# Last source tile with the high halves of the features in rows 0 to 63 and the low halves in rows 64 to 127, its edge counts stored twice

**Profiler page.** How to read it: one execution, slowest core, us unless ns; L and a number is a source line. 1 busy time by engine, 2 the same in 40 slices (tenths; PEclk the granted TensorE clock), 3 DMA queues, 4 the chain that set the end, 5 groups by cost and what they waited for, 6 DMA issues and landing times.

```text
span 2916.6 us, 40191 instructions
## 1 busy us (share of the span) xinstructions
PE 2404.2 (82%) x14486; PEld 1802.4 (62%) x14486; DVE 1066.9 (37%) x2860; ACT 450.7 (15%) x1226; POOL 874.0 (30%) x627
## 2 busy tenths in 40 slices
PE   5285555842859999999997888999999994999997
PEld 2151113531547776677774457888888884888886
DVE  7688885502321011112115745112210577111111
ACT  0030000000015000004104822000110002222221
POOL 6888887787830000000002310000000000233332
PEclk6595556975979999999998979999999997999999
DMA  9922226925460999960243000444344434577666
GB/s 339 298 1 0 0 1 201 294 12 169 67 188 0 227 275 246 194 200 0 75 157 113 1 1 1 137 145 136 124 136 149 153 119 139 168 206 213 208 190 175
DMA packets 297786, 397.77 MB, mean 136 GB/s; under 512 B 177974, under 2 KB 241229, under 8 KB 297611
## 3 DMA queue, kind: packets, MB, share of 16 engines
q1 hardware_dynamic: 115530, 268.24, 28.7%
q10 hardware_dynamic: 109760, 108.20, 13.5%
q0 software_dynamic: 72400, 20.04, 8.2%
HBM read 279.30 MB, written 99.82 MB: 130 GB/s over the span
## 4 chain that ended last, share of the span: by engine, by line
PE 61%; POOL 14%; DVE 8%; DMA 7%; issue 6%; ACT 2%; ACTq 1%; DVEq 1%; POOLq 0%; SPq 0%
PE ps L1959 13%; PE ps L2270 8%; PE ps L2271 8%; POOL odd_counts L602 7%; PE ps L2364 7%; PE ps L2355 7%; POOL at_counts L602 7%; PE ps L1886 4%; DMA odd_counts<-tarena 3%; PE ps L1977 3%; DVE late L1147 2%; DMA odd_counts<-harena 2%; PE ps L2090 2%; PE ps L2203 2%; PE ps L2226 2%
## 5 line engine op out<-in xcount | busy, mean ns | idle before, releaser
L2270 PE MATMUL ps<-harena,ring 128*128 128x257 f16 (+1 forms) x2500 | 551.5, 272 | 8.7 <-DVE harena L1553 3.8
L2271 PE MATMUL ps<-harena,ring 128*128 128x256 f16 x2500 | 551.3, 271 | 0.0
L1959 PE MATMUL ps<-ring,harena 128*128 128x320 f16 x3800 | 514.8, 298 | 5.8 <-DMA ring<-at_counts 4.3
L1959 PEld LDWEIGHTS ps<-ring,harena 128*128 128x128 f16 x3800 | 372.6, 98 | 144.6 <-DMA ring<-at_counts 5.0
L602 POOL DMA_INDIRECT at_counts<-harena x208 | 330.6, 1589 | 85.8 <-issue 78.4
L602 POOL DMA_INDIRECT odd_counts<-harena x208 | 328.9, 1581 | 78.9 <-issue 60.1
L1147 DVE SCALAR_TENSOR_TENSOR late<-ps,ring 128x512 f16<-128x512 f32 x416 | 287.3, 746 | 21.8 <-PE ps L1848 10.7
L1848 PE MATMUL ps<-harena,ident 104*128 104x512 f32 x208 | 186.5, 1014 | 116.2 <-DVE late L1147 115.2
L2270 PEld LDWEIGHTS ps<-harena,ring 128*128 128x128 f16 x2500 | 243.2, 97 | 44.8 <-DVE harena L1591 5.9
L2271 PEld LDWEIGHTS ps<-harena,ring 128*128 128x128 f16 x2500 | 241.8, 97 | 31.1
L1977 PE MATMUL ps<-feat,wl 128*128 128x320 f32 x448 | 127.4, 446 | 111.0 <-DVE feat L1229 109.9
(11 more groups left out here) (398 smaller groups left out, 2538.6 us busy)
## 6 DMA issues: line engine op xcount, KB each, us to landing
ring<-at_counts SPq DMA_DIRECT2D x145, 800.0 KB
ring<-L_ffn_W SPq DMA_DIRECT2D x64, 1024.0 KB, 5.1
ring<-ad_counts SPq DMA_DIRECT2D x50, 800.0 KB
at_counts<-tarena ACTq DMA_DIRECT2D x5, 4000.0 KB, 22.5
odd_counts<-tarena ACTq DMA_DIRECT2D x5, 4000.0 KB
at_counts<-ring ACTq DMA_DIRECT2D x25, 800.0 KB
ad_counts<-xrows ACTq DMA_DIRECT2D x25, 800.0 KB, 6.1
xrows<-odd_counts SPq DMA_DIRECT2D x20, 800.0 KB
```

What stands on the lines that cost most here:

```text
L1959: ins = M(ps[:, 2 * f + h, 0:c], part[:, t, (2 * k + f) * P:(2 * k + f + 1) * P], chunk[q][:, s, h * HB:h * HB + c], start=(t == 0 and par ...
L2270: M(ps[:, i, 0:wide], lhs, hh[:, t, 0:wide], start=(t == 0), stop=False)
L2271: ins = M(ps[:, i, 0:F], lhs, hl[:, t, :], start=False, stop=(t == T - 1))
```

**Old kernel.**

- measured, median of 3: 2910.95 us
- span of the profiled execution: 2916.6 us
- TensorE busy with matmuls: 2404.2 us (82%), x14486
- VectorE, ScalarE, GpSimd busy: 1066.9, 450.7, 874.0 us
- DMA, mean over the span: 136 GB/s

**Computes.**

```python
N, F = 3125, 256          # nodes, features; x = x + part(layernorm(x)) four times
def sage(h, src, dst, Wl, bl, Wr, gamma, beta):        # 3 layers: 256-512-512-256
    agg = segment_sum(h[src], dst, num_segments=N)
    out = (agg / max(deg, 1)[:, None]) @ Wl + bl + h @ Wr
    return relu(batchnorm(out, gamma, beta))
# then: an attention over slices (8 heads, 64 slices)
def hconv(x, W, b, src, dst, n):                       # used twice, with a PReLU after each
    xt = x @ W
    m = segment_sum(xt[src], dst, num_segments=n) * Binv[:, None]
    return segment_sum(m[dst], src, num_segments=n) * Dinv[:, None] + b
# then: a mixture of 8 experts, top 2 of each row
```

**Change tried.** The last source tile's padding rows are used. Rows 0 to 63 of its features hold the high halves of its 53 nodes (and 11 rows of padding), rows 64 to 127 the low halves of the same nodes, both in `hh`. So that both meet the same counts, the stored matrix holds the counts of rows 0 to 63 of that tile a second time in rows 64 to 127 (the last chunk's store is split in three), and, for the transposed matrix, its last 64 columns repeat the 64 before them (small GpSimd copies in each chunk). The features entering layers 1 and 2 are copied in the same way across columns. The matmul with `hl` of the last tile is left out in layers 1 and 2 and in the four convolution sweeps; layer 0 keeps it. The columns of ones that count degrees are zeroed in rows 64 to 127 of that tile.

```diff
@@ -362,6 +364,10 @@
 
         def part_nodes(h):
             return slice((NB - 1) * BC + PART_AT[h], (NB - 1) * BC + PART_AT[h] + PART_USED[h])
+
+        def sums_stored(n):
+
+            return 16 * sum(3 if m % NB == NB - 1 else 1 for m in range(n % 2, n + 1, 2))
 
         def odd_part(q, h):
             at_word = (((NB - 1) * NB + q) % 2 * BT * BC, 2 * BT * BC - BT * HB + q * BT * PART_LOAD[1], q * BT * PART_LOAD[2])[h]
...
@@ -505,8 +511,8 @@
                 released(1, NB - 1 + h)
                 for q in range(NB):
                     load_part_odd(q, h)
-            for k in range(2):
-                sp.wait_ge(sum_out[k], 16 * len(range(k, NB * NB, 2)))
+            for n in (NB * NB - 2, NB * NB - 1):
+                sp.wait_ge(sum_out[n % 2], sums_stored(n))
             for l in range(1, 3):
                 with sp.Fori(0, NB) as b:
                     for k in range(PASSES[l]):
...
@@ -623,14 +629,23 @@
                     blocks_cleared(g // FIRST_GROUPS, odd_zeroed)
                 add_group(g + 1, odd_flat, odd_added)
 
+            pool.wait_ge(tables_summed, NB * NB + (PARTS - 1) * NB)
+            for q in range(NB):
+                nc.gpsimd.tensor_copy(chunk[q][:, :, BC - TWIN:], chunk[q][:, :, BC - P:BC - TWIN]).then_inc(columns_twinned, 1)
+
             pool.wait_ge(ent[0][5], NB * 4 + 1)
             pool.dma_start(wr2, w["L0_gnn_Wr1"].rearrange("(d p) f -> p d f", p=P)).then_inc(wr1_in, 16)
             pool.wait_ge(agg[0][1], (NB - 1 + PARTS) * 4 + 1)
             pool.dma_start(wl2, w["L0_gnn_Wl1"].rearrange("(d p) f -> p d f", p=P)).then_inc(wl1_in, 16)
+            twin_columns = tfeat[:, :, N // P * P:N // P * P + TWIN], tfeat[:, :, T * P - TWIN:]
+            pool.wait_ge(agg[0][2], (NB - 1 + PARTS) * 4 + 1)
+            nc.gpsimd.tensor_copy(twin_columns[1], twin_columns[0]).then_inc(columns_twinned, 1)
             pool.wait_ge(ent[1][5], NB * 8 + 1)
             pool.dma_start(wr3, w["L0_gnn_Wr2"].rearrange("(d p) f -> p d f", p=P)).then_inc(w2_in, 16)
             pool.dma_start(wl3, w["L0_gnn_Wl2"].rearrange("(d p) f -> p d f", p=P)).then_inc(w2_in, 16)
 
+            pool.wait_ge(agg[1][2], NB * 4 + 1)
+            nc.gpsimd.tensor_copy(twin_columns[1], twin_columns[0]).then_inc(columns_twinned, 1)
             pool.wait_ge(chunk_used[NB - 1], FIRST[3] + 1)
             pool.wait_ge(agg[2][0], 2 * NB + 2)
             pool.dma_start(wout, w["L0_ffn_W_out"].rearrange("(h c) o -> c h o", c=DH)).then_inc(late_w, 16)
...
@@ -782,10 +797,16 @@
                 b, q = n // NB, n % NB
                 wait(tables_summed, n + 1 if b < NB - 1 else n + (PARTS - 1) * NB + 1)
                 if n >= 2:
-                    wait(sum_out[n % 2], 16 * (n // 2))
-                act.dma_start(at[:, b, q * BT * BC:(q + 1) * BT * BC], chunk_flat[q]).then_inc(sum_out[n % 2], 16)
-            for k in range(2):
-                wait(sum_out[k], 16 * len(range(k, NB * NB, 2)))
+                    wait(sum_out[n % 2], sums_stored(n - 2))
+                if b == NB - 1:
+                    wait(columns_twinned, q + 1)
+                if q < NB - 1:
+                    act.dma_start(at[:, b, q * BT * BC:(q + 1) * BT * BC], chunk_flat[q]).then_inc(sum_out[n % 2], 16)
+                else:
+                    tail = (BT - 1) * BC
+                    act.dma_start(at[:, b, q * BT * BC:q * BT * BC + tail], chunk_flat[q][:, 0:tail]).then_inc(sum_out[n % 2], 16)
+                    for half in (slice(0, TWIN), slice(TWIN, P)):
+                        act.dma_start(at[half, b, q * BT * BC + tail:(q + 1) * BT * BC], chunk_flat[q][0:TWIN, tail:]).then_inc(sum_out[n % 2], 16)
 
             bn_sqrt(2, 4)
...
@@ -826,6 +847,8 @@
                             nc.scalar.activation(halves(F)[0][:, t, :], ps[:, i % 4:i % 4 + 1, 0:F], ACT.Copy, scale=scale_of(2)[:, 0:1]).then_inc(hi, 1)
 
                 def enter_block(b, last):
+                    if last:
+                        wait(columns_twinned, NB + l)
                     half_relu(l, b, 1)
                     high_rows(b, (0, 1))
                     half_done(l, b, 0)
...
@@ -841,6 +864,8 @@
                     enter_block(b, False)
                 enter_block(NB - 1, True)
                 if l == 1:
+                    for n in (NB * NB - 2, NB * NB - 1):
+                        wait(sum_out[n % 2], sums_stored(n))
                     turn_adjacency(0, NB + 3)
                     wait(c_sum, 1)
                     nc.scalar.activation(w3norm, ps[:, 7, SCOL - 1:SCOL], ACT.Sqrt, scale=float(HID)).then_inc(c_norm, 1)
...
@@ -911,6 +936,11 @@
 
             def conv_copy(t, i, k):
                 wait(c_tps, t + (k * T + BT + 1))
+                if k == 0 and t == T - 1:
+                    twice = [P, 2, 2, TWIN]
+                    nc.scalar.activation(feat[:, 0:2, i * P:(i + 1) * P].rearrange("p f (r c) -> p f r c", r=2),
+                                         turn_out(k, i).rearrange("p (f c) -> p f c", f=2)[:, :, 0:TWIN].unsqueeze(2).to_broadcast(twice), ACT.Copy).then_inc(c_tcp, 1)
+                    return
                 nc.scalar.activation(feat[:, 0:2, i * P:(i + 1) * P], turn_out(k, i).rearrange("p (f c) -> p f c", f=2), ACT.Copy).then_inc(c_tcp, 1)
 
             def conv_high(t, i, k):
...
@@ -1356,23 +1386,35 @@
                     rows, hi, lo, tps, tcopied, rps, rdone = ent[1]
                     hh, hl = halves(HID)
                     dve.wait_ge(sc_ready, 1)
-                    with dve.Fori(0, NB) as b:
+
+                    def low_rows(b):
                         for i in range(BT):
                             dve.wait_ge(hi, b * BT + (i + 2))
                             t = bass.ds(b * BT + i, 1)
-                            V.scalar_tensor_tensor(out=hl[:, t, :], in0=ps[:, i % 4:i % 4 + 1, :], scalar=scale_of(1)[:, 0:1], in1=hh[:, t, :],
+                            rows_, low = (slice(0, P), hl) if i < BT - 1 or not isinstance(b, int) else (slice(TWIN, P), hh)
+                            V.scalar_tensor_tensor(out=low[rows_, t, :], in0=ps[rows_, i % 4:i % 4 + 1, :], scalar=scale_of(1)[rows_, 0:1], in1=hh[rows_, t, :],
                                                    op0=ALU.mult, op1=ALU.subtract).then_inc(lo, 1)
+
+                    with dve.Fori(0, NB - 1) as b:
+                        low_rows(b)
+                    low_rows(NB - 1)
                 elif l == 1:
                     rows, hi, lo, tps, tcopied, rps, rdone = ent[2]
 
                     hh, hl = halves(F)
                     dve.wait_ge(sc_ready, 2)
-                    with dve.Fori(0, NB) as b:
+
+                    def low_rows(b):
                         for i in range(BT):
                             dve.wait_ge(hi, b * BT + (i + 2))
                             t = bass.ds(b * BT + i, 1)
-                            V.scalar_tensor_tensor(out=hl[:, t, :], in0=ps[:, i % 4:i % 4 + 1, 0:F], scalar=scale_of(2)[:, 0:1], in1=hh[:, t, :],
+                            rows_, low = (slice(0, P), hl) if i < BT - 1 or not isinstance(b, int) else (slice(TWIN, P), hh)
+                            V.scalar_tensor_tensor(out=low[rows_, t, :], in0=ps[rows_, i % 4:i % 4 + 1, 0:F], scalar=scale_of(2)[rows_, 0:1], in1=hh[rows_, t, :],
                                                    op0=ALU.mult, op1=ALU.subtract).then_inc(lo, 1)
+
+                    with dve.Fori(0, NB - 1) as b:
+                        low_rows(b)
+                    low_rows(NB - 1)
                 else:
                     rows, lo, tps = ent[3]
                     dve.wait_ge(x_in, 48)
...
@@ -1494,7 +1536,9 @@
             for k in range(2):
                 half = slice(k * DH, (k + 1) * DH)
                 V.tensor_copy(pmat[half, :, :].rearrange("p k o -> p (k o)"), ps[half, 3 + 2 * k:5 + 2 * k, :].rearrange("p k c -> p (k c)")).then_inc(f_dve, 1)
-            V.memset(conv_halves[0][0][:, :, F:F + 2], 1.0).then_inc(c_ones, 1)
+            o.mark(V.memset(conv_halves[0][0][:, :, F:F + 2], 1.0))
+            o.settle()
+            V.memset(conv_halves[0][0][TWIN:P, T - 1, F:F + 2], 0.0).then_inc(c_ones, 1)
             dve.wait_ge(f_bias, T)
 
             def add_ffn(t):
...
@@ -1521,12 +1565,17 @@
                 dve.wait_ge(conv[1], t + 1)
                 normalized(urow[:, i, :], t).then_inc(conv[0], 1)
 
+            def lower(t, hh, hl):
+
+                return (slice(TWIN, P), hh) if isinstance(t, int) and t == T - 1 else (slice(0, P), hl)
+
             def conv_low(t, i, k):
 
                 hh, hl = conv_halves[0]
                 dve.wait_ge(conv[4], t + (k * T + 1))
-                V.scalar_tensor_tensor(out=hl[:, bass.ds(t, 1), :], in0=product_out(k, i).unsqueeze(1), scalar=scale_of(3 + k)[:, 0:1],
-                                       in1=hh[:, bass.ds(t, 1), 0:F], op0=ALU.mult, op1=ALU.subtract).then_inc(conv[5], 1)
+                rows_, low = lower(t, hh, hl)
```

(37 more changed lines are left out.)

**Effect.** The edit hardly moved the run time (-0.48%).

In the first comparison the changed kernel took 0.9952 of the time of the kernel before, 95% interval 0.9937 to 0.9968: medians 2899.07 us (six executions, 2891.56 to 2901.90) and 2911.37 us. In a second one on another occasion the ratio was 0.9981, 0.9962 to 1.0001 (medians 2903.25 us of twelve executions, 2892.41 to 2924.23, and 2910.94 us). The median of all 18 executions is 2899.8 us. So it is faster by 6 to 14 us by the ratios and by 8 to 12 by the medians, though the second interval alone just reaches no gain. In the second comparison its executions spread more widely than those of the kernel before: 29 of these in one session lay between 2905.94 and 2916.72, and of all the others two were above 2920. The sessions of the experiments ran on different chips, so a kernel is compared with the kernel before of its own session.

The account below looks back on a forecast made before the run. TensorE was taken as the bound where the change acts. Gains of 11.0, 5.4 and 2.7 us less 2.7, 1.0 and 0.5 gave 14.9, rounded down to 14.5: 2896.5 us, range 2890 to 2903.

Parts of the forecast that it names:

- the class of under 0.2%: Whole kernel: the outcome that the time ends within 0.2% of the kernel before, chance 0.05 (faster 0.93, slower 0.02).
- The convolutions: Four convolution sweeps: 100 matmuls less at 0.110 us, worth 11.0 us, before about 1 us lost at VectorE's evictions.
- lost cover: Convolution sweeps: a bank's last group is one matmul shorter, so VectorE's evictions are less covered, about 1 us lost.
- Layer 2: Sage layer 2: 20 matmuls less at 0.136 us, worth 2.7 us.
- Layer 1: Sage layer 1: 40 matmuls less at 0.136 us, worth 5.4 us, of which about 2.7 us should not arrive.
- the absorption: Layer 1's first passes, DMA saturated: about 2.7 us saved ahead of a late chunk load only lengthens the wait for it.
- the rule: Layer 1: what the passes ahead of the awaited chunk load save is lost; with five passes, about 2.7 us.
- The added work: Last block's stores about 4 us later, ahead of ScalarE's batch-norm square root: 0.5 us allowed; other copies and memsets tiny.
- the forecast's 14.9: Whole kernel: sum of the forecast's gains and losses in us, rounded down to 14.5 for the narrow blocks.

**Why the prediction was right, and where three of its terms were wrong.**

The time was forecast at 2896.5 us, 2890 to 2903, and came out at 2899.1 and 2903.3 us in two comparisons, 2899.8 us over all 18 executions; the second median lies just above the range, and its ratio, 0.9981, in the class of under 0.2% that had a chance of 0.05. The main cause of the gain is the one forecast: 160 matmuls less on an engine that had almost no gaps. With all 160 put back and the rest of the change kept, the kernel took 2913.2 us against 2910.5 us for the kernel before.

**The convolutions, forecast as 100 matmuls of 0.110 us less 1.0 us of lost cover, 10.0 us: right in sum, the cover mis-sized.** The four sweeps shrank from 597.3 to 587.9 us, by 9.4. The distance between matmuls is 0.1095 us, so the matmuls are worth 10.95. But with these 100 alone put back the sweeps grew by only 7.7 us: the lost cover is 3.3 us, as gaps at block boundaries where TensorE waits for VectorE to empty a bank (11.9 us of such gaps, 8.0 with the matmuls back). The other 1.7 us of the 9.4 come from the rest of the change, which left smaller gaps with as many matmuls as before; why was not tried, and no term of the forecast had it. On the distance, the Trainium skill, "TensorE: Matmul & The Clock Gate", section "Back-to-back issue gap", has a formula for an isolated gap, 256 / 2.4 + 2.5 = 109.2 ns at 256 columns; the trace, at a granted clock of 1.00, has 109.5 ns. The section also says that in a stream of weight loads and matmuls, as this one is, the formula counts too much at large sizes (131 ns at 512 columns); this case's 136 ns at 320 columns don't bear that out, and the measurement decides.

**Layer 2, forecast at 2.7 us: right.** Its sums went from 132.7 to 130.0 us.

**Layer 1, forecast at 5.4 us of which 2.7 would only lengthen a wait for a chunk load: the absorption was wrong.** With the 60 sage matmuls back the stage took 358.6 us, without them 353.3, the full 5.3 us, and no wait for a chunk stood in either profile. The wait in the kernel before's profile, 4.1 us of idling and then 40 matmuls in 8.1 us instead of 5.4 (granted clock 0.76 and 0.56 as means of the stretches of 5 us around and behind the idling, 1.00 ahead of it and from 1235 us on), belonged to that execution. With all 160 matmuls back, the same count as before and the transposes in place, the stage took 358.6 us and had no wait. Nor had the kernel before itself with a part of its transposes moved or with plain copies for them (358.6 us both, 7.2 less than in its own profile), and it was no faster for it (2913.0 and 2910.8 us). The profiled span of the kernel before, 2916.6 us, is also 8.2 us above the median span of its 29 executions in one session. I had taken one execution's wait for a property of the kernel. The reading was off by a block too: the wait was in the fourth block, behind seven passes and not five, so the rule would have made it 3.8 us and not 2.7.

**Late transposes can take part of the gain back, a wait that the forecast didn't have.** ScalarE issues 125 transposing DMAs during layer 1 and can take the batch norm's square root behind layer 1 only after the last of them. That last issue fell between 1252 and 1331 us in the profiles, while layer 1 of the changed kernel ends at 1309 to 1312 and that of the kernel before, where no chunk load is waited for, at about 1316. In one profile (the 100 convolution matmuls back) the root came 18.7 us late for TensorE, in another (the last store moved) 5.8 us. Removing 5 us of matmuls ahead of that point leaves 5 us less room. With five of the 25 pieces issued later the changed kernel took 2897.4 us, against 2903.3 us for the changed kernel beside it; with plain copies instead of transposes no execution exceeded 2899.5 us, where the changed kernel had six of 18 above 2906. All six fell in the second comparison's session; of the 11 executions beside them with five pieces later, with and without the late store, none was above 2906. That the two longest executions, 2922.6 and 2924.2 us, were such cases was not seen in a trace, and since the kernel before had executions of up to 2929 us with a part of its transposes moved out of the way, there is probably another source that stays open.

**The added work, forecast at 0.5 us: mis-sized, it is 2.6 us.** I had seen that the stores of the last block start later and would be issued "just before" the square root ahead of layer 1, and stopped there. The last store waits for an earlier one to land, and ScalarE waits with it: VectorE's variance was ready at 852.2 us, the root began at 855.9. That earlier store took 9.2 us to land, where the kernel before had it within 4.5; the load of 1 MB of weights that now runs beside it, issued at 842.5 instead of 830.5 us since it stands behind GpSimd's new copies, is the likely reason, which no run isolated. From the last table sum to layer 1's first product it took 17.9 us before and 20.6 after. With the store moved behind the first relus it took 17.1, and the root followed the variance within 0.2 us.

The terms as measured are 7.7 us for the convolution matmuls, 5.3 for layer 1, 2.7 for layer 2, less 2.6 for the added work ahead of layer 1, and 1.7 that the rest of the change gave in the sweeps: 14.8 us, nearly the forecast's 14.9. The gain of layer 1 was put 2.6 us too low and the 1.7 not seen; the lost cover was put 2.3 us too low and the cost of the stores 2.1. That these errors cancelled is luck. The measured gain of 6 to 14 us lies below the sum. Late transposes are a part of that, but not all: the changed kernel's profiled executions without a late root (2891.6 and 2894.6 us) are among its fastest, and even with plain copies, where no root was late in the profile, that execution took 2891.8 and the median was 2898.0. Where the typical execution spends the rest no trace shows.

The two profiles differ by 26.8 us. The stages account for 14.8 and the chunk wait for 7.2; most of the rest lies ahead of layer 1, where the last table sum began at 842.4 in the one and at 839.8 in the other (839.8 to 844.3 over all profiles).

**What to carry to other kernels.**

A tile that is mostly padding costs TensorE as much as a full one here (in layer 1 the eight matmuls left out of a block, with 53 real rows of 128, gave back 1.1 us, 0.136 each like the others). So packing the second half of a split operand into the padding rows pays by the full distance of a matmul wherever the engine runs without gaps, as the full 5.3 us in layer 1 show: count the matmuls, multiply by the distance between starts, and then look at each block boundary for the cover that the evictions lose, here 3.3 of 10.95 us. (The Trainium skill states the first part, "TensorE: Matmul & The Clock Gate", section "Why this matters for your kernels": a single matmul over 32 rows takes the time of one over 128. No run here times one matmul over fewer rows against the same over 128.)

An engine that both issues DMAs and does a small step on the critical path should have that step ahead of any issue that waits for a landing. Here the square roots behind such issues cost some 3.4 us in each of the seven profiles with the store in its place and up to 18.7 us in one. Moving the last store and seven of the 25 pieces behind such steps gave the lowest median of the study, 2892.2 us, though its interval doesn't part it from the store moved alone (2896.3 us).

A wait put in front of an engine's other work moves all of it. GpSimd's new copies moved a weights load 12 us later, into the stretch in which the stores had the DMA engines to themselves: ask of each new wait which DMAs stand behind it in the same queue.

Before a wait of a few microseconds in one profile enters a forecast, ask whether the kernel has it in every execution; a second profile would have shown that this one doesn't.

**What the runs showed of the hardware that was not expected.**

The transposing DMAs are dear to their issuer and uneven. Each moves 160 KB. In the run with the convolution matmuls back an issue held ScalarE's queue for 1.2 to 14.9 us, with a median of 1.68; plain copies of the same bytes 0.33 to 1.6 us, median 0.485. Between 956 and 1300 us the same queue took this share of the 16 DMA engines in the changed kernel with transposes, then with plain copies:

```profile
q10 hardware_dynamic: 87072, 39.30, 65.4%
```

```profile
q10 hardware_dynamic: 21600, 40.97, 31.8%
```

Columns: packets, MB, share. About the same bytes in four times the packets and twice the engines' time. And the same sequence of 125 transposes, started at 956 to 959 us, ended its issue after 293 us in one profiled execution (the changed kernel) and after 373 in another (with the convolution matmuls back); what makes this difference was not found. The Trainium skill, "DMA: Bandwidth & Descriptors", section "DMA Transpose (X-bar)", says that the plain transpose can be issued by the Sync and Scalar engines alone, and that GpSimd reaches the same hardware by a gather with transpose. No run here tried either way past ScalarE's queue.
